# A two-layer language-model tower: Mixture's down bias in two float32r products, and attention's products for maxima between its scores

**Trace summary.** How to read it: one execution, slowest core, us unless ns; L and a number is a source line. 1 busy time by engine, 2 the same in 40 slices (tenths; PEclk the granted TensorE clock), 3 DMA queues, 4 the chain that set the end, 5 groups by cost and what they waited for, 6 DMA issues and landing times.

```text
span 998.8 us, 21041 instructions
## 1 busy us (share of the span) xinstructions
PE 933.3 (93%) x6247; PEld 635.2 (64%) x6262; DVE 663.6 (66%) x1839; ACT 541.9 (54%) x1067; POOL 489.4 (49%) x779
## 2 busy tenths in 40 slices
PE   4879999999998888889999999998999999999998
PEld 3656666666665555555666666666766667767665
DVE  5868788888887888877888878886434344344331
ACT  1335555555555555544555555555566556655664
POOL 0064545545457888883455554544343433434410
PEclk9989999999999999998999999999999999999999
DMA  3000000000001222210000000000000000000000
GB/s 97 3 1 1 1 0 0 0 0 0 1 1 49 58 63 54 64 33 1 1 1 0 0 0 0 1 1 2 11 17 11 16 16 11 16 15 11 16 11 22
DMA packets 18991, 15.10 MB, mean 15 GB/s; under 512 B 5762, under 2 KB 18946, under 8 KB 18946
## 3 DMA queue, kind: packets, MB, share of 16 engines
q1 hardware_dynamic: 18946, 14.52, 5.2%
HBM read 10.32 MB, written 4.19 MB: 15 GB/s over the span
## 4 chain that ended last, share of the span: by engine, by line
PE 75%; DVE 11%; POOL 7%; issue 5%; DMA 1%; DVEq 0%; ACT 0%; POOLq 0%; SPq 0%
PE bank L1205 12%; PE bank L1027 7%; PE bank L1036 7%; PE bank L1185 7%; PE bank L1028 6%; DVE nmax L723 6%; PE bank L1186 6%; PE bank L1002 6%; PE bank L949 5%; PE bank L1015 4%; PE bank L974 3%; POOL stat L353 2%; PE bank L991 2%; PE bank L1195 2%; PE bank L992 2%
## 5 line engine op out<-in xcount | busy, mean ns | idle before, releaser
L360 POOL TENSOR_TENSOR XN<-XC,stat 128x252 f32<-128x252 f32 x128 | 85.3, 666 | 216.0 <-PE bank L1036 210.9
L723 DVE TENSOR_REDUCE nmax<-bank 128x1 fp32r<-128x512 f32 x256 | 165.0, 686 | 34.6 <-PE bank L1002 29.9
L353 POOL TENSOR_TENSOR stat<-stat,half 128x4 f32<-128x4 f32 x128 | 134.1, 1048 | 91.1 <-DVE stat L641 88.3
L496 ACT ACTIVATE PT<-bank 128x512 f32<-128x512 f32 x256 | 139.5, 595 | 45.9 <-PE bank L1028 45.3
L1036 PE MATMUL bank<-PT,XN 128*64 128x256 f32 x1024 | 138.3, 392 | 0.0
L545 ACT ACTIVATE PT<-bank 128x512 f32<-128x512 f32 x256 | 132.0, 605 | 11.2 <-PE bank L1186 11.1
L468 ACT ACTIVATE OT<-bank 128x256 f32<-128x256 f32 x96 | 36.8, 384 | 183.1 <-PE bank L1036 132.2
L1205 PE MATMUL bank<-PT,W 128*64 128x256 f32 x1024 | 122.8, 382 | 0.0
L446 ACT ACTIVATE X<-bank 128x512 fp32r<-128x512 f32 x128 | 76.3, 596 | 78.7 <-PE bank L949 78.7
L1027 PE MATMUL bank<-QH,X 128*128 128x512 f32 x256 | 116.0, 453 | 0.5 <-ACT Q L489 0.4
L1185 PE MATMUL bank<-X,WH 128*128 128x512 f32 x256 | 107.5, 420 | 0.8 <-ACT K L536 0.8
(11 more groups left out here) (135 smaller groups left out, 1679.7 us busy)
## 6 DMA issues: line engine op xcount, KB each, us to landing
WR<-experts SPq DMA_DIRECT2D x64, 129.0 KB, 2.0
out<-H SPq DMA_DIRECT2D x32, 128.0 KB, 1.7
W<-pack SPq DMA_DIRECT2D x5, 252.5 KB, 4.0
W<-pack SPq DMA_DIRECT2D x1, 251.0 KB, 5.1
W<-pack SPq DMA_DIRECT2D x1, 243.0 KB, 5.7
tk<-tokens SPq DMA_DIRECT2D x1, 64.0 KB, 4.4
route_sb<-route SPq DMA_DIRECT2D x1, 0.2 KB
```

The costliest lines, as they stand in the source:

```text
L353: pl.tensor_tensor(stat[:, par, 3, :], stat[:, par, 2, :], half[:, :], ALU.pow).then_inc(sigma_done, 1)
L496: sc_.activation(PT[:, par, kt, :], bank[4 + kt % 2][:, :], ACT.Exp, scale=SCALE).then_inc(s.e_ready, 1)
L723: v.tensor_reduce(nmax[:, par, t:t + 1], bank[2 + t % 2][:, :], axis=AX, op=ALU.max, negate=True).then_inc(s.max_ready, 1)
```

**Starting point.**

| what | value |
|---|---|
| TensorE, products | 933.3 us, 93% of the span |
| VectorE | 663.6 us, 66% |
| ScalarE | 541.9 us, 54% |
| GpSimd | 489.4 us, 49% |
| first attention, from the first turn's maxima to the last values | about 66 to 304 us |
| second attention | about 452 to 689 us |
| Mixture | about 691 to 997 us |
| TensorE's granted clock, mean | 0.993 |

**Computes.**

```
h = embed(x)
h = h + attention0(norm(h))
h = h + routed(norm(h))        # an expert for each block of tokens, two layers of 128
h = h + attention1(norm(h))
h = h + mixture(norm(h))
mixture:  mask = one_hot(top_2(x @ Wg + bg)).sum()            # 8 experts
          g    = gelu(x @ W1[e] + b1[e])                       # 64 -> 128
          out  = sum over e of mask[e] * (g @ W2[e] + b2[e])   # 128 -> 64
```

**Change tried.** In Mixture, b2 is stored twice, under each other. At the start VectorE rounds it to float32r and forms, in a new tile BH, its rounded value in eight rows and what the rounding left in the next eight, once in the left and once in the right half of the columns, with zeros elsewhere. `gate_masks` writes the mask of taken experts twice, so K2 has 24 mask rows, and `down_bias` becomes two float32r products over all 128 columns of the array, each for one half of the sequence, both accumulating into the same bank. It moves ahead of `turn_masks` and `turn_back`.

In attention, TensorE's order becomes: ..., scores 0 and 1, product for maxima 0 of i+1, turn back of i-1, scores 2, product 1, scores 3, products 2 and 3, values 0 to 3. VectorE's becomes: low parts, maxima 0 and 1, finish, maxima 2 and 3, squares, sum.

```diff
-CONSTS = 7
-HIGHS, LOWS = 5, 4
+CONSTS = 8
+HIGHS, LOWS = 5, 6
...
+        BH = sb("BH", [P, 2, P], F32R)
+        b2h = sb("b2h", [P, D], F32R)
...
+            pl.memset(f32(BH[:, :, :]), 0.0).then_inc(consts_set, 1)
...
-                sc_.activation(K2[D:D + 2 * NEXP1, par, :], bank[1][D:D + 2 * NEXP1, :],
+                sc_.activation(K2[D:D + 3 * NEXP1, par, :], bank[1][D:D + 3 * NEXP1, :],
                                ACT.Copy).then_inc(f1.m2_ready, 1)
...
                 for low, full, high in lows:
                     v.tensor_tensor(low, full, f32(high), ALU.subtract).then_inc(low_set, 1)
+                rows = slice(D, D + 3 * NEXP1)
+                dve.wait_ge(consts_set, CONSTS)
+                link(v.tensor_copy(b2h[rows, :], w("b2")[rows, :]))
+                for h in range(2):
+                    v.scalar_tensor_tensor(BH[rows, h, h * D:(h + 1) * D], f32(b2h[rows, :]), w("b2low")[rows, :],
+                                           w("b2")[rows, :], ALU.mult, ALU.add).then_inc(low_set, 1)
...
                 low_parts(0, 0)
-                maxima(0, 0)
+                maxima(0, 0, range(NT))
 
                 def body(i, par):
-                    squares_on(s, after, i + 4, par)
-                    sum_on(s, after, i + 5, 1 - par)
                     if has(i + 1):
                         low_parts(i + 1, 1 - par)
+                        maxima(i + 1, 1 - par, range(2))
                     if not known(i) or i >= 1:
                         finish(i - 1, 1 - par)
                     if has(i + 1):
-                        maxima(i + 1, 1 - par)
+                        maxima(i + 1, 1 - par, range(2, NT))
+                    squares_on(s, after, i + 4, par)
+                    sum_on(s, after, i + 5, 1 - par)
...
-                v.tensor_scalar(MK[:, :, D + NEXP1:D + 2 * NEXP1], took[:, :, 0:NEXP1], TAKEN / 2, None,
+                v.tensor_scalar(MK[:, :, D + NEXP1:D + 3 * NEXP1].rearrange("p t (a e) -> p t a e", a=2),
+                                took[:, :, 0:NEXP1].unsqueeze(2).to_broadcast([P, NT, 2, NEXP1]), TAKEN / 2, None,
                                 ALU.is_gt).then_inc(f1.mk_ready, 1)
...
                     scores(i, par, 0)
                     scores(i, par, 1)
+                    if has(i + 1):
+                        scores_for_max(i + 1, 1 - par, 0)
                     if not known(i) or i >= 1:
                         turn_back(s, before, i - 1, 1 - par)
                     scores(i, par, 2)
+                    if has(i + 1):
+                        scores_for_max(i + 1, 1 - par, 1)
                     scores(i, par, 3)
                     if has(i + 1):
-                        scores_for_max(i + 1, 1 - par, 0)
-                        scores_for_max(i + 1, 1 - par, 1)
+                        scores_for_max(i + 1, 1 - par, 2)
+                        scores_for_max(i + 1, 1 - par, 3)
                     if not has(i + 1):
                         pe.wait_ge(s.ql_ready, NSEQ)
                         meanwhile()
-                    values(i, par, lane, 0)
-                    values(i, par, lane, 1)
-                    if has(i + 1):
-                        scores_for_max(i + 1, 1 - par, 2)
-                        scores_for_max(i + 1, 1 - par, 3)
-                    values(i, par, lane, 2)
-                    values(i, par, lane, 3)
+                    for kt in range(NT):
+                        values(i, par, lane, kt)
...
-                rows = D + 2 * NEXP1
+                rows = D + 3 * NEXP1
                 for h in range(2):
-                    last = mm(bank[5 + par][h * D:(h + 1) * D, 0:HALF], w("b2", rows),
-                              f32(K2[0:rows, par, h * HALF:(h + 1) * HALF]), start=True, stop=False)
+                    last = mm(bank[5 + par][:, 0:HALF], BH[0:rows, h, :], K2[0:rows, par, h * HALF:(h + 1) * HALF],
+                              start=(h == 0), stop=False)
                 last.then_inc(f1.b2_ps, 1)
...
                 for e in range(4, NEXP1):
                     up(i, par, e)
+                down_bias(i, par)
                 if has(i + 1):
                     turn_masks(i + 1, 1 - par)
                 if not known(i) or i >= 1:
                     turn_back(f1, a1, i - 1, 1 - par)
-                down_bias(i, par)
                 for e in range(4):
                     down(i, par, e)
...
-    put("b2", x["L1_ffn_b2"], D + NEXP1)
+    put("b2", np.concatenate([x["L1_ffn_b2"]] * 2, 0), D + NEXP1)
+    put("b2low", -np.ones(NEXP1, np.float32), D + 2 * NEXP1)
```

More of the change, by code:

```diff
@@ L60 @@
          ("cq0", 1), ("ck0", 1), ("cq1", 1), ("ck1", 1), ("cv", 1),
-         ("c0", 2 * (D + 1)), ("b2", D), ("w2", NEXP1 * D),
+         ("c0", 2 * (D + 1)), ("b2", D), ("b2low", 1), ("w2", NEXP1 * D),
          ("wo0", D), ("bo0", 1), ("ws", NLAY0 * WROW)]
@@ L718, in low_parts, with maxima @@
                                     ALU.subtract).then_inc(s.ql_ready, 1)
-                def maxima(i, par):
-                    for t in range(NT):
+                def maxima(i, par, tiles):
+                    for t in tiles:
                         dve.wait_ge(s.s_ps, i * NT + (t + 1))
```

**After the run.** Change in run time: -1.8%.

The changed kernel takes 982.26 us (981.64 to 983.73) beside 1000.34 for the kernel before (a fourth run joins the three known earlier): 0.9818 of its time [0.9806, 0.9831], 18.1 us less. The forecast was 984.5, 15.4 less. The profiled execution took 982.62, its span 980.8, both 18.0 under the one before.

| stretch of the span | before | after | forecast | measured |
|---|---|---|---|---|
| start to the first spread | 68.71 | 70.89 | +0.5 | +2.2 |
| two first turns | 18.20 | 17.61 | | -0.6 |
| 60 turns, each | 7.32 | 7.05 | -9.6 | -16.7 |
| from attention to the next attention | 156.31 | 156.90 | +0.6 | +0.6 |
| last spread to Mixture's first up | 8.39 | 9.19 | +0.5 | +0.8 |

A forecast was written before the change was run, and what follows sets the result against it. VectorE's loop was taken to bound attention turns, narrowly over TensorE's, and TensorE's issue to bound Mixture. From 1000.6 us, -9.6 - 7.4 + 0.5 + 0.6 + 0.5 = -15.4 gave 985.2, as a median 984.5; range 974 to 997.

The forecast's parts named there:

- The mechanism in attention: Attention: reordering shortens the 0.2 us wait for maxima at the turn's end; 0.16 a turn, 9.6 us over 60 turns.
- a gap ahead of tile 3: Attention: a gap in TensorE ahead of tile 3's product for maxima was listed as a sign of being wrong.
- the loop through VectorE, 7.11: Attention: tile 1's product, its maximum, finish, two maxima and the spread add up to 7.11 us and bound the turn.
- the loops' excess of the kernel before: Attention: turns inside hardware loops run a little longer, mean 7.32 against 7.27 us; the prediction let this stand.
- the first rival: Attention: TensorE alone bounds, a turn is 6.98 us, the whole 977 us; chance 0.13.
- The third rival: Attention: the addition into H, with 0.09 us margin, runs into GpSimd's subtraction; at worst 1019 us, chance 0.11 (above 998).
- the rival with the weight loads: Mixture: weight loads bound the bias products, 0.33 us or more for both; 987 us, inside the forecast's range.
- the other side of the subtraction: Mixture: removing four narrow down-bias products saves 0.49 us a sequence; with 0.26 added, 0.23 x 32 = 7.4 us go.
- The mask write: Mixture: doubled elements take it from 0.17 to 0.34 us at most, covered by 0.67 us before its use.
- The entry to the routed stage: Once: GpSimd is later because squares and sum come behind finish; 0 to 1.3 us, taken as 0.6.
- The entry to Mixture: Once: the first gate comes 1.39 us later against 1.09 of cover; 0 to 0.9 us, taken as 0.5.
- The start: Once: three small VectorE operations join the weights' preparation; 0.5 to 0.9 us, taken as 0.5.

The follow-up runs named there:

- values_less: The changed kernel without the values products of the second tile of keys (four of sixteen): 977.83 us.
- squares_first: The changed kernel with squares and sum back at the start of VectorE's turn: 976.95 us.
- pool_late: The changed kernel with one more small GpSimd multiplication ahead of XN in each attention turn: 989.02 us.
- moves_bias_late: The changed kernel with the edits of late_bh and squares_first together, and the bias products behind turn_masks and turn_back: 976.40 us.
- after_again: The changed kernel unaltered, measured once more on the same chip: 982.38 us.
- late_bh: The changed kernel with the three operations forming BH moved from the start to VectorE's first turn of the first attention: 978.43 us.
- bias_only: The kernel before with the new down bias alone, attention in its old order: 996.55 us.

**Why the prediction was right, and which step was mis-sized.**

**The mechanism in attention** was right: in the new order the wait for maxima at the turn's end, 0.2 us, nearly goes. A wait does stand in another place, ahead of tile 3. The working had it: tile 3 was put near 4.7, and it starts at 84.89 - 80.19 = 4.70. But it counted 0.15 of wait there, and there is 0.25 (tile 3 starts 0.49 behind tile 2, where 0.245 would do), because tile 2 comes at 4.21 and not 4.30. And it named a gap ahead of tile 3 as a sign of being wrong, though its own sum held one. No run takes this wait away; what it costs in the turns written out is open.

**The step that failed in size is the loop through VectorE, 7.11.** Counted from the spread in the turn above (80.19), tile 1's maximum starts at 3.95 (4.00 predicted), `finish` at 4.56 (4.65), the third maximum at 5.57 (5.76), and the last ends at 6.85 (7.05). Of these 0.20 us, 0.05 come with tile 1's product, 0.04 with its maximum, 0.10 with `finish` and 0.01 with the last pair. Most of it is the handovers on VectorE: the prediction let each operation start where the row of the previous one ends. In the trace one that waits for nothing starts 0.08 to 0.1 before that: `finish` at 84.75 behind a maximum that ends at 84.83, the pair at 85.76 behind an addition that ends at 85.84. So VectorE's loop is 6.91 with the spread's 0.06, close to the 6.90 that the turns written out take in `values_less`, and TensorE's 7.01 bounds the turn written out, near its predicted 7.06 (values from 5.13, 0.11 later than added up, because they follow tile 3 by 0.43 and not 0.315, but 1.88 long, not 2.04).

Inside the loops `finish` grows by 0.11 ahead of the addition, so VectorE comes to 6.91 + 0.11 = 7.02, and some additions there take longer (next paragraph): the turns have 7.06, with TensorE's full work and with less. So the prediction named the right engine for the loops, and the wrong one for the turns written out. I had added the loops' excess of the kernel before (0.05) to a 7.11 and so stood at 7.16; the mean of all turns is 7.05. That 0.11 times 60 is the 7 us that attention gave beyond the forecast. In size attention lies close to the first rival (TensorE alone, 6.98, with 977 for the whole); its reason holds only where the turns are written out. That the sum came out within 3 us of the forecast is in part luck, since the start and Mixture took 5 of these 7 back.

**The third rival** was right in kind and small here: the margin of 0.09 that I worked out for the addition into H is about used up in the loops. At 560.36 + 0.72 the subtraction ends at 561.08 and the addition at 561.36, 0.28 behind it, as the earlier trace rows say, with a duration of 0.43, hence free. In a part of the turns it is not (0.445 on the mean against 0.430). The price is at most the 0.03 a turn that `squares_first` gives back, and `pool_late` shows the fall: 6.6 us for one small operation more on GpSimd. The Trainium skill (SBUF — State Buffer, "Summary: rules for kernel authors") says that of two such instructions the second to issue "fully blocks" until the first is done. The trace agrees that it ends behind the first; it loses less than a whole instruction, since 0.28 after the other's end is less than the 0.43 that it takes alone.

**Mixture.** The two products are priced by their columns: 0.235 against the 0.26 taken, so the rival with the weight loads fell. What failed is the other side of the subtraction: 0.49 for the four narrow products was not all theirs. The stretch from 849.12 to the end of the down block held 20 narrow products in 2.31 (TensorE's timeline, before):

```profile
849.12 0.65 PE L1195 MATMUL bank<-K,W 80*64 80x256 f32 x4
...
851.43 0.66 PE L949 MATMUL bank<-W,XS 128*128 128x128 f32 x4
```

Now 0.235 and a block of 1.88 stand there, 2.115: 0.195 saved and not 0.23. The first narrow products behind wide ones cost some 0.06 more, and that now falls on the down block (1.88, not 851.43 - 849.61 = 1.82; `moves_bias_late`, where wide products also precede it, has 1.88 too). Over 32 sequences Mixture goes from 307.77 to 301.9 where the clock is up, 0.18 each and 5.9 in all, within the bounds given (5.1 to 7.8) and below the 7.4 taken. In the changed kernel's profile a further 1.5 is lost in the first products up: 0.56 to 0.63 long at a granted clock of 0.76, where others take 0.40:

```profile
676.00:683.00 7.00, 6.04 (x24) 4.85 (x25) 2.46 (x14) 5.31 (x9) 2.16 (x4) 0.76 0.00 0
```

The columns are stretch, length, busy us and instructions of TensorE, its weight loads, VectorE, ScalarE and GpSimd, granted clock, DMA share, GB/s. The same stretch of `after_again`:

```profile
676.00:683.00 7.00, 5.55 (x32) 4.43 (x34) 3.92 (x23) 5.96 (x11) 2.90 (x6) 1.00 0.00 0
```

The mask write went from 0.17 to 0.18 and is covered, as forecast.

**Once each.** The entry to the routed stage was sized right (0.6, from squares and sum at the end of the turn: `squares_first` takes it away whole). The entry to Mixture was 0.8, not 0.5, by the same cause. The start was mis-sized too: the operation behind the three starts at 36.89, and without them it would stand at about 36.05, right behind the last weight's low part (35.98 + 0.15, less the overlap): 0.84 us, not 0.5. Beyond it a fall of the clock came in some profiles, which no step of the prediction looked for.

**What to carry to other kernels.**

Put the products for a later reduction between other products, and the vector work that nobody waits for behind the last reduction only if the engine that takes it over has time: here the reordering gave 15 us, and putting the squares back gave 2 us (on top of `late_bh`) to 5 us (alone) more. A small operation at the start costs its time on the chain of the first weights and can be moved to where its engine waits anyway. When a term is a block of equal products, read how long the block behind it becomes too: here the 0.06 us for the change between kinds of product went over to it.

**What the runs showed of the hardware.**

A VectorE operation that waits for nothing starts 0.08 to 0.1 us before the previous one's end in the trace; a chain added up from durations is late by that for every handover. An addition under a GpSimd subtraction of 0.72 ends 0.28 to 0.29 behind it, whether it started 0.33 (0.68 long), 0.44 (0.56 long) or 0.57 (0.43 long) into it.

TensorE's granted clock can fall after a pause and need not. In the stretch 36 to 42 us the six profiles with the three operations at the start show 0.77, 0.72, 0.80, and three times 1.00; the six without them there, the kernel before among them, show 1.00. The lowest, `bias_only` (columns as in the stretches above):

```profile
36.00:42.00 6.00, 3.25 (x52) 2.65 (x51) 4.06 (x10) 1.30 (x3) 0.00 (x0) 0.72 0.00 0
```

The levels are 1.2 and 2.4 GHz, and 0.72 to 0.80 is a mean over both: cut into single microseconds, `bias_only` has 1.00 while TensorE stands idle (36 to 38), 0.50 behind that (39 to 41) and 1.00 again from 42. The longest idle time of TensorE there is 2.53 to 2.75 us where the operations are there and 1.68 to 1.90 where they are not. Where it fell, the first spread came at 70.8 to 71.5; where not, at 69.2 to 69.9. Six against six is too few to call the longer pause the cause. That the time falls by 3.8 us (`late_bh`) when the operations move out of the changed kernel's start is shown; on top of `squares_first` the same move gave 0.8, no more than the intervals allow by chance.
